# Half blocks as the unit of loads and slots in a graph layer on one Trainium2 core

## The edit

A block is loaded in two halves of 512 KB (two of its four 128-row parts each), each into a half slot of its own with its own wait and release; there are 48 half slots in the same SBUF. TensorE counts `used` twice in each product, VectorE's two adds of a block each wait for one half. How many blocks right of the diagonal are kept is no longer 4 in each row but chosen by `kept_blocks`, so that no row ends with more than 21 blocks held. Far pieces are at most two blocks wide (512 KB) in place of four, and a row leads with four of them in place of two. The prologue has one stage every 6 steps in place of 4, and the plan's assumed times are those of halves.

```diff
-BAND = 4
-SLOTS = 24
+SLOTS = 48
+HELD = 21
+PH = RB // 2
-AGAIN_ROWS = [2, 3, 4, 5, 6, 7, 8, 9, 10, 0, 1]
-EVAC_AT = (6, 6)
+EVAC_AT = (8, 6)
-X_SLOTS, SCRATCH_SLOT = (SLOTS - 3, SLOTS - 2), SLOTS - 1
+PACE = 6
+X_SLOT, SCRATCH_SLOT = SLOTS - 6, SLOTS - 2
+def kept_blocks():
+    taken, kept = [1] * G, [0] * G
+    for c in range(G):
+        for g in range(c - 1, -1, -1):
+            if all(t < HELD for t in taken[g:c + 1]):
+                for r in range(g, c + 1):
+                    taken[r] += 1
+                assert kept[g] == c - g - 1
+                kept[g] += 1
+    return kept
+BAND = kept_blocks()
+AGAIN_ROWS = [g for g in range(2, G) if g + BAND[g] < G - 1] + [0, 1]
 def far_pieces(g):
-    first, n = g + BAND + 1, G - 1 - BAND - g
+    first, n = g + BAND[g] + 1, G - 1 - BAND[g] - g
...
-    cuts = -(-n // RB)
+    cuts = -(-n // 2)
...
-    lead, far = far[:2], far[2:]
+    lead, far = far[:4], far[4:]
...
-LOAD, TURN, ADD, FOLD, PIECE, PRODUCT, DEGREE, SCALE = 2.49, 2.0, 2.4, 2.0, 2.2, 1.97, 1.3, 3.0
+LOAD, TURN, ADD, FOLD, PIECE, PRODUCT, DEGREE, SCALE = 1.25, 2.5, 1.2, 2.0, 1.3, 1.97, 1.6, 3.0
...
-                    if before["product"] is not None:
-                        sp.wait_ge(used, before["product"]["m"] + 1)
...
-                elif ld["split"] is not None:
-                    src = adjt[ld["g"], ld["c"]]
-                    sp.dma_start(tile(ld)[:, 0:2], src[:, 0:2]).then_inc(slot_in[ld["slot"]], 16)
-                    sp.dma_start(tile(ld)[:, 2:4], src[:, 2:4]).then_inc(split_in, 16)
-                else:
-                    sp.dma_start(tile(ld), adjt[ld["g"], ld["c"]]).then_inc(slot_in[ld["slot"]], 16)
+                for part in ld["parts"]:
+                    before, slot, a = part["before"], part["slot"], part["a"]
+                    if before is not None:
+                        old = before["load"]
+                        if old["summed"] is not None:
+                            sp.wait_ge(summed, old["summed"][before["a"]])
+                        if old["far"] is not None:
+                            sp.wait_ge(far_done, old["far"])
+                        if old["product"] is not None:
+                            sp.wait_ge(used, 2 * old["product"]["m"] + before["a"] + 1)
...
+                        sp.dma_start(half_block(ld, a),
+                                     adjt[ld["g"], ld["c"]][:, PH * a:PH * (a + 1)]).then_inc(slot_in[slot], 16)
...
                 for k in range(RB):
+                    if k == PH:
+                        mm.then_inc(used, 1)
+                        wait_load(pe, ld, 1)
```

More of the change, by code:

```diff
@@ L25 @@
 SLOPE = 0.01
+def kept_blocks():
[10 more added lines that the diff above has]
+AGAIN_ROWS = [g for g in range(2, G) if g + BAND[g] < G - 1] + [0, 1]
 def far_pieces(g):
-    first, n = g + BAND + 1, G - 1 - BAND - g
+    first, n = g + BAND[g] + 1, G - 1 - BAND[g] - g
     if n <= 0:
         return []
-    if n < RB:
-        parts = RB // n if n < 3 else 1
-        return [(k, parts, TS * first, TS * n, 0) for k in range(0, RB, parts)]
-    cuts = -(-n // RB)
+    if n == 1:
+        return [(k, 2, TS * first, TS, 0) for k in range(0, RB, 2)]
+    cuts = -(-n // 2)
     widths = [n // cuts + (i < n % cuts) for i in range(cuts)]
@@ L49, in row_order @@
     order = lead + [at[t] if t in at else far.pop(0) for t in range(n)]
-    order += [g] + list(range(g + 1, min(g + BAND + 1, G)))
+    order += [g] + list(range(g + 1, g + BAND[g] + 1))
     if g == G - 1:
@@ L60, in new_step @@
     def new_step(kind, g, c, t):
-        ld = dict(n=len(steps), kind=kind, g=g, c=c, summed=None, far=None, product=None, split=None)
+        ld = dict(n=len(steps), kind=kind, g=g, c=c, summed=None, far=None, product=None, parts=[])
         steps.append(dict(n=len(steps), kind=kind, g=g, c=c, t=t, load=ld, block=0, deg=None, closes_row=False))
@@ L81, in make_steps @@
                 elif nth == 2:
+                    step["with"] = first_of_row
+                    first_of_row["summed"] = step["load"]["summed"] = (adds + 1, adds + 2)
                     adds += 2
-                    step["with"] = first_of_row
-                    first_of_row["summed"] = step["load"]["summed"] = adds
                 elif nth < blocks:
+                    step["load"]["summed"] = (adds + 1, adds + 2)
                     adds += 2
-                    step["load"]["summed"] = adds
                 else:
+                    step["load"]["summed"] = (adds + PH, adds + RB)
                     adds += RB
-                    step["load"]["summed"] = adds
-                    step["load"]["split"] = g
                 step["folds"] = nth == blocks - 1
@@ L96, in make_steps @@
             step["fars"] = fars
-    again = [(g, c) for g in AGAIN_ROWS for c in range(g + BAND + 1, G)]
+    again = [(g, c) for g in AGAIN_ROWS for c in range(g + BAND[g] + 1, G)]
     again[XT_AT:XT_AT] = [None, None]
@@ L117, in make_plan @@
     free_at = {s: 0.0 for s in range(SLOTS)}
-    for s in (*X_SLOTS, SCRATCH_SLOT):
+    for s in range(X_SLOT, SLOTS):
         free_at[s] = 100.0
@@ L153, in pe_step @@
             products.append(u)
-            ld = u["load"]
-            free_at[ld["slot"]] = max(now["pe"], ld["sum_end"])
+            for a, part in enumerate(u["load"]["parts"]):
+                free_at[part["slot"]] = max(now["pe"] - PRODUCT / 2 * (1 - a), part["sum_end"])
         return True
@@ L164, in ready, with place @@
                 return None
-            return max(ld["land"], y_at[u["c"]])
+            return max(ld["parts"][0]["land"], ld["parts"][1]["land"] - PRODUCT / 2, y_at[u["c"]])
         u["ready"] = ready
         waiting.append(u)
+    def place(ld, a):
+        while min(free_at.values()) > now["load"] - 3 * LOAD and pe_step(min(free_at.values())):
+            pass
+        while min(free_at.values()) == float("inf"):
+            assert pe_step(float("inf")), ld
+        s = min(free_at, key=lambda q: (free_at[q], q))
+        before = occupant.get(s)
+        size = ld["piece"][1] * ld["piece"][3] / (PH * TS) if ld["kind"] == "far" else 1.0
+        now["load"] = max(now["load"], free_at[s] + TURN) + LOAD * size
+        part = dict(slot=s, load=ld, a=a, before=before, nth=1 if before is None else before["nth"] + 1,
+                    land=now["load"] + 0.3, size=size)
+        part["sum_end"] = part["land"]
+        occupant[s] = part
+        free_at[s] = float("inf")
+        ld["parts"].append(part)
+        while pe_step(part["land"] - PRODUCT):
+            pass
+        return part
     reserved = []
@@ L173, in make_plan @@
         if step["kind"] in ("again", "xt") and not reserved:
-            for _ in range(2):
+            for _ in range(4):
                 s = min(free_at, key=lambda q: (free_at[q], q))
@@ L177, in make_plan @@
                 del free_at[s]
[L178 to L186, removed]
-        if step["kind"] == "far":
[L188 to L200, removed]
+        if step["kind"] == "far":
+            part = place(ld, 0)
+            now["act"] = max(now["act"], part["land"]) + PIECE * part["size"]
+            free_at[part["slot"]] = now["act"]
+            continue
+        for a in range(2):
+            part = place(ld, a)
+            if step["kind"] == "tile":
+                if step["block"] > 1:
+                    now["dve"] = max(now["dve"], part["land"]) + ADD
                 if step["block"] == 2:
-                    step["with"]["sum_end"] = now["dve"]
-            ld["sum_end"] = now["dve"]
+                    step["with"]["parts"][a]["sum_end"] = now["dve"]
+                part["sum_end"] = now["dve"]
+        if step["kind"] == "tile":
             enqueue_product(ld, False)
-            if step.get("folds"):
+            if step["folds"]:
                 now["dve"] += FOLD
@@ L211, in make_plan @@
         elif step["kind"] == "again":
-            ld["sum_end"] = ld["land"]
             enqueue_product(ld, True)
@@ L281, in layer_kernel @@
     loads = [s["load"] for s in steps]
-    row_sum = {s["g"]: s["load"]["summed"] for s in steps if s["closes_row"]}
+    row_sum = {s["g"]: s["load"]["summed"][1] for s in steps if s["closes_row"]}
     row_end = {s["g"]: s["n"] for s in steps if s["closes_row"]}
-    assert all(o is None or o["product"]["m"] < finals[0]["end"] for _, o in z_slots)
+    assert all(o is None or o["load"]["product"]["m"] < finals[0]["end"] for _, o in z_slots)
     first_main_end = chains[(0, False)]["end"]
@@ L295, in sem @@
             return ctx.enter_context(nc.semaphore(name))
-        pool_t = sb("tiles", [P, SLOTS, RB, TS])
+        pool_t = sb("tiles", [P, SLOTS, PH, TS])
         y = sb("y", [P, NB, F])
@@ L306, in layer_kernel @@
         deg = sb("deg", [P, G, RB])
-        farpart = sb("farpart", [P, 2, RB, 3])
+        farpart = sb("farpart", [P, 2, RB, 5])
         farsum = sb("farsum", [P, 2, RB])
@@ L317, in layer_kernel @@
```

(77 more changed lines are left out.)

## The computation

```python
h = jnp.maximum(_layernorm(x, axis=-1), 0.0)      # x: 8192 x 64, fp32
A = adj.at[idx, idx].add(1.0)                     # adj: 8192 x 8192, fp32
d = jax.lax.rsqrt(A.sum(axis=1))                  # degrees: row sums of A
A_hat = d[:, None] * A * d[None, :]
out = A_hat @ (h @ W + b)
mean, var = out.mean(axis=0), out.var(axis=0)
out = (out - mean) * jax.lax.rsqrt(var + BN_EPS) * gamma + beta
return x + leaky_relu(out)
```

## The kernel as it stood

| | |
|---|---|
| time, median of 3 | 843.81 us |
| profiled execution, its own time | 843.27 us |
| its span in the profile | 841.5 us |
| TensorE matmul busy | 566.3 us (67%) |
| VectorE busy | 504.3 us (60%) |
| ScalarE busy | 160.2 us (19%) |
| read from HBM | 342.07 MB |
| mean granted TensorE clock | 0.862 |

### Profiler output for the unedited kernel

One profiled execution on the slowest core, in us unless ns is written; L12 is line 12 of the kernel. 1 busy time (PEld: TensorE's weight loads), 2 busy tenths in 40 slices (PEclk: granted clock), 3 DMA queues, 4 the chain that ended last, 5 costly groups with the idle time before them and its releaser, 6 DMA issues.

```text
span 841.5 us, 11160 instructions
## 1 busy us (share of the span) xinstructions
PE 566.3 (67%) x4548; PEld 408.2 (49%) x4548; DVE 504.3 (60%) x560; ACT 160.2 (19%) x215; POOL 61.9 (7%) x62
## 2 busy tenths in 40 slices
PE   0334453544557374849596979598989899888883
PEld 0223342333445353637474758376868565444541
DVE  1483845446475859597898999899998410001003
ACT  2916753342414130211100000000000000000002
POOL 0102100000000000000010010101010300002000
PEclk9998575858687778778897989699999999999998
DMA  8999999999999999999999999999999999999993
GB/s 329 421 418 418 418 420 419 421 419 419 419 418 419 418 423 418 420 416 421 416 421 419 421 419 421 419 420 420 419 420 418 421 421 420 421 422 420 420 400 145
DMA packets 55506, 344.90 MB, mean 410 GB/s; under 512 B 6432, under 2 KB 8608, under 8 KB 20896
## 3 DMA queue, kind: packets, MB, share of 16 engines
q1 hardware_dynamic: 54688, 343.96, 99.0%
q10 hardware_dynamic: 768, 0.23, 0.1%
HBM read 342.07 MB, written 2.10 MB: 409 GB/s over the span
## 4 chain that ended last, share of the span: by engine, by line
issue 73%; DMA 13%; POOL 5%; SPq 3%; PE 3%; DVE 2%; ACT 1%; POOLq 0%; DVEq 0%; ACTq 0%
DMA tiles<-adjt_dram 13%; POOL dinv L422 2%; PE acc L469 2%; SPq L396 2%; SPq L404 2%; POOL y L426 1%; POOL rstd L418 1%; DVE tiles L704 1%; ACT tiles L571 1%; PE acc L502 0%; ACT tiles L562 0%; PE dps L487 0%; DVE var L656 0%; DVE racc L614 0%; ACT tiles L556 0%
## 5 line engine op out<-in xcount | busy, mean ns | idle before, releaser
L469 PE MATMUL acc<-tiles,y 128*64 128x256 f32 x4096 | 499.3, 401 | 80.2 <-DMA tiles<-adjt_dram 58.4
L469 PEld LDWEIGHTS acc<-tiles,y 128*64 128x64 f32 x4096 | 345.9, 145 | 212.7 <-DMA tiles<-adjt_dram 82.2
L614 DVE TENSOR_TENSOR racc<-tiles,racc 128x1024 f32<-128x1024 f32 x284 | 334.1, 1226 | 43.4 <-DMA tiles<-adjt_dram 34.3
L571 ACT ACTIVATE tiles<-tiles 128x1536 f32<-128x1536 f32 (+3 forms) x84 | 129.2, 1539 | 226.8 <-DMA tiles<-adj_dram 226.8
L479 PE MATMUL dps<-cst,racc 128*128 128x1 f32 x128 | 26.7, 330 | 121.2 <-DVE racc L627 121.2
L479 PEld LDWEIGHTS dps<-cst,racc 128*128 128x128 f32 x128 | 25.4, 295 | 129.4 <-DVE racc L627 126.8
L676 DVE TENSOR_TENSOR tiles<-acc,racc 128x256 f32<-128x256 f32 x16 | 6.7, 416 | 131.4 <-PE acc L469 131.4
L614 DVE TENSOR_TENSOR racc<-tiles 128x1024 f32<-128x1024 f32 x32 | 38.4, 1235 | 61.7 <-DMA tiles<-adjt_dram 58.7
L422 POOL TENSOR_TENSOR dinv<-deg,power 128x4 f32<-128x4 f32 x16 | 20.5, 1279 | 539.1 <-DVE deg L636 351.6
L577 ACT ACTIVATE deg<-dps,cst 128x4 f32<-128x4 f32 x5 | 1.3, 263 | 242.4 <-PE dps L479 242.4
L627 DVE TENSOR_TENSOR racc<-racc,tiles 128x512 f32<-128x512 f32 x64 | 44.3, 692 | 3.3
(11 more groups left out here) (38 smaller groups left out, 137.5 us busy)
## 6 DMA issues: line engine op xcount, KB each, us to landing
tiles<-adjt_dram SPq DMA_DIRECT2D x240, 1024.0 KB, 24.7
tiles<-adj_dram SPq DMA_DIRECT2D x44, 768.0 KB, 21.7
tiles<-adj_dram SPq DMA_DIRECT2D x31, 1024.0 KB, 23.6
tiles<-adjt_dram SPq DMA_DIRECT2D x32, 512.0 KB, 21.4
tiles<-x_dram SPq DMA_DIRECT2D x1, 2048.0 KB, 10.6
tiles<-adj_dram SPq DMA_DIRECT2D x4, 512.0 KB, 20.9
tiles<-xt_dram SPq DMA_DIRECT2D x2, 1024.0 KB, 27.0
out_dram<-tiles SPq DMA_DIRECT2D x8, 256.0 KB, 2.1
```

The costliest lines, as they stand in the source:

```text
L469: mm = nc.tensor.matmul(row[F * h:F * (h + 1), :], y[:, RB * u["c"] + k, :], tile(ld)[:, k, HALF * h:HALF * (h + 1)], start=opens and k == ...
L571: last = nc.scalar.activation(piece(ld)[:, r], piece(ld)[:, r], ACT.Copy, accum_out=farpart[:, g % 2, k + r, at:at + 1])
L614: nc.vector.tensor_tensor(part, tile(ld)[:, 2 * a:2 * a + 2], other[:, 2 * a:2 * a + 2], ALU.add).then_inc(summed, 1)
```

## Forecast, written ahead of the run

The prediction took the loads, at 420 GB/s, to bound the kernel: 12 fewer blocks save 30.0 us, giving 813.8 us, and 5 us for starved row ends makes 819 us, range 811 to 834.

## Timing with the edit

Run time went up by 3.9%.

The changed kernel takes 876.94 us (median of 4 runs, 874.56 to 878.38); the kernel before takes 843.76 us beside it. The ratio is 1.0392, with a 95% interval from 1.0372 to 1.0411: 33 us slower, where 25 us less were forecast.

A forecast was written before the change was run, and what follows sets the result against it.

The forecast's parts named there:

- The bound and the bytes: Whole kernel: loads bound it at 416 to 423 GB/s; the second sweep loses 12 blocks of 1.05 MB, saving 30.0 us.
- Doubling the number of transfers costs nothing that the rows show: All block loads, now issued as halves: more transfers add no time, so the rate stays at 420 GB/s.
- The starved row ends: Ends of seven rows with 21 blocks held and six half slots left: 5 us added in all for missing loads.
- I estimate 1 to 2 us without loads: Full row ends where the next row has no far pieces to release half slots early: 1 to 2 us without loads.
- The way to the other side: Slower case: 4 us starved per fully held row, 28 us, plus 1% of rate, 8 us, on 813.8: 850 us.
- the slower side: Whole kernel: the outcome that the change makes it slower, given a chance of 0.10 against 0.87 for faster by over 0.2%.

## Looking back

### Why the prediction was wrong

The main cause of the measured outcome: 30 us of saved loading were outweighed by some 45 us lost where the load queue stood until the half slot of its next load came free (28 us at row ends, 17 us in a hole near 110 us that the prologue makes), and by a rate that fell from 420 to 409 GB/s, which costs 21 us. The prologue is the layer norm and the product with W, which the kernel does in eight stages during the first rows.

- **The bound and the bytes were right.** The kernel is bound by its loads, and keeping 66 instead of 54 upper blocks took 12.5 MB (30 us at 420 GB/s) off the second sweep. In the full stretches after the change the DMA engines are still busy throughout (share 1.03).

- **"Doubling the number of transfers costs nothing that the rows show" put the loss of rate at nothing, and it was 21 us.** The number of transfers was indeed not what mattered; the change also shortens the pieces. A half block gives each partition 4 KB in one piece instead of 8 KB. With the kernel before, its 1 MB loads kept whole and only its array laid out in 4 KB pieces, the time rose from 842.96 to 860.42 us and the rate fell to 409 GB/s; with two loads of 512 KB for each block it was the same, 860.81 us. Over the changed kernel's 332 MB that is 21 us. The forecast read the rate by stage, and in none of the stages do 4 KB pieces prevail. The trace of the kernel before held the answer at a finer grain: its records of single packets give 314 ns for 8 KB and 163 ns for 4 KB in the mean, so 326 ns for the same bytes in two, 3.8% more; the rate lost 2.6%. The Trainium skill, page "DMA: Bandwidth & Descriptors", section "iDMA fabric — 4 AXI ports for 8 engines, asymmetric across TPBs", gives 408.7 GB/s for one load stream of 1 MiB transfers with 4 KiB rows; the trace agrees, 409 GB/s.

- **The starved row ends were named, and sized more than five times too small.** The prediction put 5 us on the ends of the seven rows that hold 21 blocks; row ends cost 28 us (the rate from 240 to 640 us is 380 instead of 409 GB/s). In a run of the changed kernel with at most 15 blocks held instead of 21, and so 18 half slots left at a full row's end instead of six, the rate from 200 to 640 us went from 382 to 408 GB/s. The step that failed was "I estimate 1 to 2 us without loads" at a row's end. The chain was seen, but not followed to the slots: the six that are left carry the next row's first three blocks, so the next load waits for the first add of that row, which VectorE makes only behind the closing adds and the degrees. At the end of row 10 the queue stood 11.2 us for the product of row 11's first block, which had landed only at 498.9 us, and 4.9 us for that add. It issued again at 505.9 us, and from there no load landed in less than 4.1 us (2 us had been assumed); the full rate was back at about 515 us. Six half slots cover 6 x 0.52 MB / 409 GB/s = 7.7 us.

- **The prologue was left out of the forecast altogether, and cost 17 us.** The change made a stage due every 6 steps instead of every 4. Eight stages then take 48 steps, as many as rows 0 and 1 have, so the last ones fall into row 1's run of kept blocks (steps 40 to 47), where VectorE has both their adds and the stages' work. Two stops of the load queue follow. ScalarE, which goes through its program in order, summed no far piece from 102.1 to 116.75 us, because it stood at the prologue except for one square of 0.6 us; the queue stood 11.7 us for a landed far piece to be summed. Then it stood 7.8 us for a product that needs the degrees of row 1, whose closing adds began at 121.2 us. Without the prologue (y a copy of x) those adds began at 94.7 us, the kernel took 859.39 instead of 876.94 us and the hole was gone; with the prologue at the old pace of 4 steps the kernel took 866.86 us.

- **The way to the other side** was named as 4 us without loads at each of the seven full row ends, 28 us, and a rate lower by 1% from smaller transfers, together 850 us. The row ends cost just that in all. For the rate the direction was right and the reason was not (the pieces, not the transfers), and 2.6% were lost; the prologue came on top. A chance of 0.10 for the slower side was far too low: the range let in only a small loss from the row ends, though the prediction itself set 7.5 us of loading in six half slots against about 10 us from the closing block to the scaled y.

The account closes to within 2 us: -30 + 21 + 28 + 17 = +36 us against +34.7 us in the span. That the row ends lack half slots is shown by the run that holds fewer blocks; it has more far pieces too, so how the 28 us divide over single waits is read from one row's end and not tested. What is not settled either is how much of the dips would go if the next row's first add did not stand behind the degrees, with six half slots left as they are; no run changed that order.

### What to carry to other kernels

When a load-bound kernel trades bytes for buffers, price three things beside the bytes: the length of the contiguous piece that each partition gets (8 KB to 4 KB cost 2.6% of the rate here, with transfers of 1 MB and of 512 KB alike), the time from a row's last load until the *last* engine in the chain gives a slot back against the loading time of the slots that are left, and every other program-ordered task that shares an engine with those that release slots. The smallest number of free slots at the worst moment counts, not the mean: 18 free half slots ran without a dip from 200 to 640 us, six lost 28 us between 240 and 640 us. A work unit that is halved changes all paces that count in units.

### What the runs showed of the hardware that was not expected

A 1 MB block loaded as two transfers of 64 partitions each, with 8 KB pieces, ran at 226 GB/s instead of 420, with the DMA engines shown as busy (share 1.02), and the kernel took 1352.86 us instead of 843.41 us. The Trainium skill, page "DMA: Bandwidth & Descriptors", section "Rules for kernel authors", advises one transfer of 128 partitions over two of partition halves because they share the same engines; the trace agrees with the advice, but two transfers that only take turns at 420 GB/s would have cost nothing here. Single 8 KB packets took 513 ns in the mean instead of 314; why is open. The same page's section "Specifications" has a limit of about 358 GB/s for one core's HBM traffic, worked out as half of what a stack gives two cores; for this program of one core the measurement decides: 420 GB/s from 640 to 800 us, and 409 GB/s with 4 KB pieces.
